# A graph layer computed as (A x) W instead of A (x W), in a pipelined two-layer graph kernel

## What was changed

The adjacency is applied to the scaled features first, with the features as the stationary operand and `adjT` moving 512 wide (`aggregate`); ScalarE copies the result to SBUF, and the product with the weights follows (`first_layer_out`). The bias is added in the VectorE step. The self loops are added by GpSimd on the four diagonal blocks of `adjT` in place; because the mask needs the adjacency without them, a DMA brings those blocks back (`restore_edges`), and `mask` waits for it. The load of x transposed is gone. Several steps change their place: a degree sum on ScalarE goes ahead of the exponentials, `mask` of slot 1 ahead of one norm, the hidden product of the third gate ahead of a transpose, and the short start has its products in another order.

```diff
-        xT = two("xT", [P, N])
+        aggT = two("aggT", [P, N])
         deg = two("deg", [P, NB])
         dinv = two("dinv", [P, NB])
-        yd = two("yd", [P, NB, D])
+        xd = z = two("xd", [P, NB, D])
...
+        self_loops = [bass.AP(tensor=v[:].tensor, offset=v[:].offset, ap=[list(v[:].ap[0]), [N + P, NB], [1, P]]) for v in adjT]
+        X1_BANK, MSG_BANK, Y1_BANK, AGG_BANK, Y_BANK = (4, 5), (4, 5), (0, 2), (4, 5), (4, 5)
...
+            def restore_edges(pair, s):
+
+                sync.wait_ge(agg_mm, after(pair, s))
+                edges = t["adjT"][bass.ds(pair * 2 + s, 1)]
+                sync.dma_start(self_loops[s], bass.AP(tensor=edges.tensor, offset=edges.offset, ap=[[N, P], [P * N + P, NB], [1, P]])).then_inc(restored[s], 16)
...
             def body(pair, par, first=False, last=False):
                 if not last:
                     load_degrees(pair + 1, 0, True)
-                    for s in range(2):
-                        load_features(pair + 1, s, True)
-                        load_nodes(pair + 1, s, True)
+                    load_nodes(pair + 1, 0, True)
+                    load_nodes(pair + 1, 1, True)
                     load_degrees(pair + 1, 1, True)
                     load_edges(pair + 1, 0, True)
                     load_edges(pair + 1, 1, True)
+                    restore_edges(pair + 1, 0)
                 if not first:
                     store(pair - 1, 0)
+                if not last:
+                    restore_edges(pair + 1, 1)
+                if not first:
                     store(pair - 1, 1)
...
-            def first_layer_in(pair, s):
-
-                pe.wait_ge(xT_in[s], loaded(pair))
+            def aggregate(pair, s):
+
+                pe.wait_ge(loops_ok, after(pair, s))
+                pe.wait_ge(xd_ok, after(pair, s))
+                for mb in range(NB):
+                    mm = nc.tensor.matmul(bank(AGG_BANK[s]), xd[s][:, mb, :], adjT[s][:, mb, :], start=mb == 0, stop=mb == NB - 1)
+                mm.then_inc(agg_mm, 1)
+
+            def first_layer_out(pair, s):
+                pe.wait_ge(agg_ok, after(pair, s))
                 for b in range(NB):
-                    mm = nc.tensor.matmul(bank(Y_BANK[s])[:, b * D:(b + 1) * D], xT[s][:, b * P:(b + 1) * P], w0T,
+                    mm = nc.tensor.matmul(bank(Y_BANK[s])[:, b * D:(b + 1) * D], aggT[s][:, b * P:(b + 1) * P], w0T,
                                           start=True, stop=True)
                 mm.then_inc(y_mm, 1)
-
-            def first_layer_adj(pair, s):
-                pe.wait_ge(adjT_in[s], loaded(pair))
-                pe.wait_ge(yd_ok, after(pair, s))
-                for nb in range(NB):
-                    for mb in range(NB):
-                        mm = nc.tensor.matmul(bank(ADJ_BANK[s])[:, nb * D:(nb + 1) * D], adjT[s][:, mb, nb * P:(nb + 1) * P],
-                                              yd[s][:, mb, :], start=mb == 0, stop=mb == NB - 1)
-                mm.then_inc(l0_mm, 1)
...
-                if not last:
-                    for s in range(2):
-                        first_layer_in(pair + 1, s)
                 gather(pair, 0)
                 if not last:
-                    first_layer_adj(pair + 1, 0)
-                    first_layer_adj(pair + 1, 1)
+                    aggregate(pair + 1, 0)
+                    aggregate(pair + 1, 1)
+                    first_layer_out(pair + 1, 0)
                 gather(pair, 1)
+                if not last:
+                    first_layer_out(pair + 1, 1)
                 if first:
                     pe.wait_ge(w_hi, GATE_WEIGHTS)
                     pe.wait_ge(w_lo, GATE_WEIGHTS)
                 gate(pair, par, 0, GATE_R, first)
+                gate_n_hidden(pair, par, 0, first)
                 if not last:
                     transpose_x1(pair + 1, 0)
                 gate(pair, par, 0, GATE_Z, first)
-                gates_n(pair, par, 0, first)
+                gate_n_input(pair, 0)
...
+            spare_products(11)
+            aggregate(0, 0)
+            spare_products(2)
             pe.wait_ge(first_in, 16)
-            first_layer_in(0, 0)
-            first_layer_adj(0, 0)
-            first_layer_in(0, 1)
-            spare_products(6)
+            first_layer_out(0, 0)
+            spare_products(14)
             transpose_x1(0, 0)
-            first_layer_adj(0, 1)
+            aggregate(0, 1)
+            first_layer_out(0, 1)
...
+            def aggregate_out(pair, s):
+                act.wait_ge(agg_mm, after(pair, s))
+                nc.scalar.activation(aggT[s][:], bank(AGG_BANK[s]), ACT.Copy).then_inc(agg_ok, 1)
...
                     new_state(pair - 1, 1)
+                if not last:
+                    degree(pair + 1, 0)
                 exps(pair, 0, first)
-                if not last:
-                    degree(pair + 1, 0)
                 exps(pair, 1, first)
                 message_out(pair, 0)
                 message_out(pair, 1)
                 if not last:
                     degree(pair + 1, 1)
-                if not first:
-                    out_norm(pair - 1, 0, False)
-                    out_norm(pair - 1, 1, False)
...
+                    aggregate_out(pair + 1, 0)
+                if not first:
+                    out_norm(pair - 1, 0, False)
+                if not last:
+                    aggregate_out(pair + 1, 1)
+                if not first:
+                    out_norm(pair - 1, 1, False)
+                gather_out(pair, 1)
+                if not last:
                     x1_norm(pair + 1, 0)
...
             def scale_in(pair, s):
                 dve.wait_ge(dinv_ok, after(pair, s))
+                dve.wait_ge(xN_in[s], loaded(pair))
+                nc.vector.tensor_tensor(xd[s][:], xN[s][:], dinv[s][:].unsqueeze(2).to_broadcast([P, NB, D]), ALU.mult).then_inc(xd_ok, 1)
+
+            def first_layer_out(pair, s):
                 dve.wait_ge(y_mm, after(pair, s))
-                nc.vector.tensor_tensor(yd[s][:], blocks(bank(Y_BANK[s])), dinv[s][:].unsqueeze(2).to_broadcast([P, NB, D]),
-                                        ALU.mult).then_inc(yd_ok, 1)
-
-            def first_layer_out(pair, s):
-                dve.wait_ge(l0_mm, after(pair, s))
-                dve.wait_ge(own_ok, after(pair, s))
                 for b in range(NB):
-                    i = nc.vector.scalar_tensor_tensor(z[s][:, b, :], bank(ADJ_BANK[s])[:, b * D:(b + 1) * D], dinv[s][:, b:b + 1],
-                                                       own[s][:, b, :], ALU.mult, ALU.add).then_inc(z_ok, 1)
+                    nc.vector.scalar_tensor_tensor(z[s][:, b, :], bank(Y_BANK[s])[:, b * D:(b + 1) * D], dinv[s][:, b:b + 1],
+                                                   b0_rep[:], ALU.mult, ALU.add).then_inc(z_ok, 1)
 
...
             def mask(pair, s):
                 dve.wait_ge(exp_ok, after(pair, s))
+                dve.wait_ge(restored[s], loaded(pair))
                 nc.vector.tensor_tensor(em[s], em[s], adjT[s][:], ALU.mult).then_inc(em_ok, 1)
...
                     second_norm(pair - 1, 0)
+                mask(pair, 1)
+                if not first:
                     second_norm(pair - 1, 1)
-                mask(pair, 1)
-                if not first:
                     second_shift(pair - 1, 0)
+                if not last:
+                    scale_in(pair + 1, 0)
+                if not first:
                     second_shift(pair - 1, 1)
                 combine_mixed(pair, 0)
                 if first:
                     weights_lo(CONV2_WEIGHTS, GATE_WEIGHTS)
                 combine_mixed(pair, 1)
                 if not last:
-                    scale_in(pair + 1, 0)
                     scale_in(pair + 1, 1)
                 xc_lo(pair, 0)
                 xc_lo(pair, 1)
@@ -979,10 +996,10 @@
                     first_layer_out(pair + 1, 0)
                     first_layer_sum(pair + 1, 0)
                     first_layer_norm(pair + 1, 0)
+                nm_lo(pair, 1)
+                if not last:
+                    first_shift(pair + 1, 0)
                     first_layer_out(pair + 1, 1)
-                    first_shift(pair + 1, 0)
-                nm_lo(pair, 1)
-                if not last:
                     first_layer_sum(pair + 1, 1)
...
-            def first_layer_own(pair, s, first):
-
-                pool.wait_ge(yd_ok, after(pair, s))
-                if not first:
-                    pool.wait_ge(farl_ok, after(pair - 1, s))
-                    pool.wait_ge(mixedl_ok, after(pair - 1, s))
-                nc.gpsimd.tensor_tensor(own[s], yd[s][:], dinv[s][:].unsqueeze(2).to_broadcast([P, NB, D]), ALU.mult).then_inc(scaled_ok, 1)
-                pool.wait_ge(scaled_ok, after(pair, s))
-                nc.gpsimd.tensor_tensor(own[s], own[s], b0_rep[:].unsqueeze(1).to_broadcast([P, NB, D]), ALU.add).then_inc(own_ok, 1)
+            def add_self_loops(pair, s):
+
```

(81 more changed lines are left out.)

## What the kernel has to compute

```python
adj_hat = adj + eye(N)
d = sum(adj_hat, axis=-1) ** (-0.5)
adj_norm = d[..., :, None] * adj_hat * d[..., None, :]
H = matmul(adj_norm, X)
out = relu(einsum('bnf,of->bno', H, W) + b)          # L0
x = layernorm(x + out)
...
msg = relu(x @ w_msg.T + b_msg)
A = exp(-dist) * mask            # mask is adj
x_nmp = einsum('bnm,bmd->bnd', A, msg)
...
r, z = sigmoid(gi_r + gh_r), sigmoid(gi_z + gh_z)
nn_ = tanh(gi_n + r * gh_n)
x = layernorm(x + (1 - z) * nn_ + z * x)
```

## Baseline

| what | value |
|---|---|
| median of 3 runs | 448.39 us (447.88 to 449.67) |
| the profiled execution: time, span | 448.64 us, 446.8 us |
| mean granted TensorE clock | 0.981 |
| busy: TensorE, VectorE, ScalarE, GpSimd | 419.8, 356.8, 258.0, 156.3 us |
| share of the chain that ended last: TensorE, VectorE, ScalarE, DMA | 81%, 5%, 4%, 4% |
| adjacency product: busy, instructions (two for each matmul) | 58.8 us, 512 |
| gather: busy, instructions | 57.4 us, 128 |

### Its profile

How to read it: one execution, slowest core, us unless ns; L and a number is a source line. 1 busy time by engine, 2 the same in 40 slices (tenths; PEclk the granted TensorE clock), 3 DMA queues, 4 the chain that set the end, 5 groups by cost and what they waited for, 6 DMA issues and landing times.

```text
span 446.8 us, 7944 instructions
## 1 busy us (share of the span) xinstructions
PE 419.8 (94%) x2648; PEld 354.6 (79%) x2648; DVE 356.8 (80%) x891; ACT 258.0 (58%) x526; POOL 156.3 (35%) x141
## 2 busy tenths in 40 slices
PE   8776989999999999999999999999999999999990
PEld 6665968899878988799878988799878988789570
DVE  2597867899868986899878987799878987799644
ACT  3346852757656673656646673666747673664533
POOL 2540015324622165323623165323713155321122
PEclk9896999999999999999999999999999999999997
DMA  7950090204810084203910074203920071000101
GB/s 260 370 195 23 11 384 7 73 0 151 290 57 23 1 289 160 72 1 132 310 51 23 0 292 154 70 0 111 313 69 24 0 276 52 0 0 1 47 1 48
DMA packets 37285, 48.52 MB, mean 109 GB/s; under 512 B 1552, under 2 KB 18576, under 8 KB 37136
## 3 DMA queue, kind: packets, MB, share of 16 engines
q1 hardware_dynamic: 37264, 48.25, 31.4%
HBM read 44.05 MB, written 4.19 MB: 108 GB/s over the span
## 4 chain that ended last, share of the span: by engine, by line
PE 81%; DVE 5%; ACT 4%; DMA 4%; issue 3%; POOL 1%; DVEq 0%; POOLq 0%; ACTq 0%
PE ps L312 16%; PE ps L313 16%; PE ps L314 16%; PE ps L329 11%; PE ps L420 10%; DMA adjN<-in_adjN 4%; PE ps L361 3%; PE ps L320 2%; ACT adjN L541 2%; PE ps L341 2%; PE ps L371 2%; PE ps L456 1%; PE ps L413 1%; POOL rstd L1113 1%; DVE stats L747 1%
## 5 line engine op out<-in xcount | busy, mean ns | idle before, releaser
L312 PE MATMUL ps<-sig_h,w2h 128*128 128x256 f32 x320 | 92.8, 290 | 1.0 <-issue 1.0
L313 PE MATMUL ps<-sig_l,w2h 128*128 128x256 f32 x320 | 90.8, 284 | 0.0
L314 PE MATMUL ps<-sig_h,w2l 128*128 128x256 f32 x320 | 90.7, 283 | 0.0
L1113 POOL TENSOR_TENSOR rstd<-rstd,neg_half 128x4 f32<-128x4 f32 x32 | 47.5, 1483 | 91.6 <-DVE rstd L753 91.6
L312 PEld LDWEIGHTS ps<-sig_h,w2h 128*128 128x128 f32 x320 | 60.6, 190 | 3.7 <-issue 3.4
L329 PEld LDWEIGHTS ps<-yd,adjT 128*128 128x128 f32 x512 | 58.3, 192 | 6.1 <-issue 3.5
L329 PE MATMUL ps<-yd,adjT 128*128 128x128 f32 x512 | 58.8, 275 | 2.3 <-DVE yd L763 2.3
L313 PEld LDWEIGHTS ps<-sig_l,w2h 128*128 128x128 f32 x320 | 60.4, 189 | 0.3
L314 PEld LDWEIGHTS ps<-sig_h,w2l 128*128 128x128 f32 x320 | 60.4, 189 | 0.0
L420 PE MATMUL ps<-em,msg 128*128 128x512 f32 x128 | 57.4, 592 | 0.0
L528 ACT ACTIVATE xN<-xN,shift,rstd 128x128 f32<-128x128 f32 x64 | 26.3, 483 | 52.3 <-DVE shift L758 52.3
(11 more groups left out here) (132 smaller groups left out, 936.8 us busy)
## 6 DMA issues: line engine op xcount, KB each, us to landing
adjT<-in_adjT SPq DMA_DIRECT2D x16, 1024.0 KB, 7.4
adjN<-in_adjN SPq DMA_DIRECT2D x15, 1024.0 KB, 5.6
xT<-in_xT SPq DMA_DIRECT2D x16, 256.0 KB, 5.7
xN<-in_xN SPq DMA_DIRECT2D x16, 256.0 KB, 2.8
out<-mixed SPq DMA_DIRECT2D x16, 256.0 KB, 2.4
em<-in_w2T SPq DMA_DIRECT2D x1, 1088.0 KB, 10.8
adjN<-in_adjN SPq DMA_DIRECT2D x2, 512.0 KB, 3.8
gate_tiles<-in_staged SPq DMA_DIRECT2D x1, 576.0 KB, 12.1
```

The costliest lines, as they stand in the source:

```text
L312: nc.tensor.matmul(o, wh, parts[0], start=start, stop=False)
L313: nc.tensor.matmul(o, wh, parts[1], start=False, stop=False)
L314: return nc.tensor.matmul(o, wl, parts[0], start=False, stop=stop)
L1113: nc.gpsimd.tensor_tensor(out_, src, neg_half[:, 0:out_.shape[1]], ALU.pow).then_inc(done, 1)
```

## Measured

New time over old: 1.0052, so slower.

| kernel | median | runs | ratio to the kernel before, 95% interval |
|---|---|---|---|
| before | 450.74 us | 20 | 1 |
| after | 452.69 us | 20 | 1.0052 (1.0032 to 1.0072) |

The change made the kernel slower by half a per cent. The ratio is worked out from all the runs with its interval and is not the quotient of the two medians, which is 1.0043. The 20 runs of before include the three shown further up. The profiled execution of after has a span of 451.9 us and that of before 446.8 us, a quick one among its runs, so the two traces lie further apart (5.1 us) than the medians (1.95 us).

What follows compares the result with a forecast made beforehand. TensorE was taken as the bound: 0.26 us less a pair, about 2 us over eight pairs, with the start's loss and the first pair's gain cancelling. Forecast 446.3 us, range 443.3 to 449.5; no base time was stated.

Steps and rivals of the forecast that it cites:

- The pairs: Middle of the run: TensorE bounds; two aggregations take 6.88 us against 7.14 us, 0.26 us less a pair, additions off the path.
- The first pair: First pair, 51.28 us before: wins back about 1.2 us, half its first layer no longer waiting behind the mixing sums.
- The start: Start of the program: copy and later weights push the second graph's scaling and tap sums about 1.2 us later.
- The rival named beforehand: Seven pairs: self loops or normalisation late, TensorE stands 0.8 us in each, giving 452 us; no separate chance given.

## Looking back

### Why the prediction was wrong

**The outcome and its main cause.** 446.3 us were predicted, 0.5% faster; the kernel became 0.5% slower (ratio 1.0052). The main cause is the start of the program, in which the first pair's first layer is computed with nothing to hide it. With the start alone put back to the old order, and all later pairs changed, the kernel took 446.39 us, 0.9908 of the kernel before. By the runs the change without its start is thus worth nine tenths of a per cent, and its start loses that and half a per cent more.

**The pairs: right.** The argument was that TensorE bounds them, that two aggregations of the gather's shape take 6.88 us instead of 7.14 us, and that what is added stays off the path. Measured: 6.87 us, 50.31 us a pair instead of 50.57 us, and no matmul of TensorE waiting for a self loop in any of them. The saving is small because both shapes move the same number of columns (64 instructions of 128 and 16 of 512). If what goes is a fixed cost of each instruction, 0.27 us over 48 fewer instructions is 5.6 ns each; that is an estimate, as no run parts it from the exchange of moving and stationary operand. The Trainium skill, "TensorE: Matmul & The Clock Gate", section "Wait — 56ns, not 53.3ns?", has a fixed cost of about 2.5 ns for each matmul behind the columns. The trace agrees that the columns are not all of it, and the estimate in this 32-bit case is about twice as large.

**The first pair: right.** It was to win back about 1.2 us, because half of the first layer no longer waits behind the mixing sums, and went from 51.28 to 50.23 us. In the trace of before, the adjacency product of that pair stood 1.30 us for the scaled features; after the change no product of it waits for an operand.

**The start: the step that failed.** The prediction said that in the start the copy and the later weights push the second graph's scaling and the tap sums behind it about 1.2 us later, which the first pair gives back. The term was sized far too small: the first row transposes came 7.24 us later. The scale factor came 4.8 us later (23.98 against 19.19 us), VectorE began the second graph's output step 5.3 us later, and the first convolution product 5.8 us later; the last 1.5 us is the half clock of the 15 matmul instructions behind that product, which the kernel with the old start had as well. What the estimate left out is what was serial in the first graph's path and hidden nowhere in an empty pipeline:

- TensorE's product with the adjacency started at 12.11 us instead of 10.03 us: it waits for the adjacency to land, at 10.7 us, and then for GpSimd's 1.27 us. In the old order the addition was no part of this path. (The adjacency itself landed 0.9 us earlier in the trace of before, at 9.7 us.)
- TensorE stood for 3.94 us ahead of it, and its granted clock was half, 1.2 of 2.4 GHz, for most of it: 5.34 us, against 3.81 us for the old product and 3.60 us with the gap filled by spare products.
- The copy, covered by two spare products, and the weights product came behind: 2.0 us until VectorE could start, where the old order had its weights product done before the scale factor was known.

Together 5.6 us (19.47 against 13.88 us at the first graph's output step).

**It is not one graph's path alone.** The start computes two graphs. With only the first put back to the old order the ratio was 1.0002, with only the second 1.0014, and with both 0.9908. The second graph has a path of the same kind, its adjacency landing at 23.2 us in the kernel with the first graph put back, then GpSimd, an aggregation, a copy and a product, and it ends at the same VectorE step. Moving the second graph's operands ahead in the queues left the ratio at 1.0048: the first graph's norm and transposes still stood ahead of that step, and by the move their copy ended 3.1 us later (30.8 instead of 27.7 us).

**The rival named beforehand** had the wrong place: TensorE standing 0.8 us for late operands in each of seven pairs, which gave 452 us. It stands for self loops 5.3 us in all, in the start. That the measured 452.69 us lies so near is luck.

**What stays open.** The share of the granted clock. Filling the gap ahead of the first aggregation with spare products gave a ratio of 1.0009, with an interval (0.9981 to 1.0036) that touches the change's own, and in that profile the low clock only moved to the second aggregation. The clock does not carry the gain of the pairs: at the same mean granted clock, 0.981, the runs with the old start took 445.6 to 447.0 us and those of the kernel before beside them 448.9 to 450.9 us. Open, too, is the size of that gain: of the 3.7 us between the medians of the kernel before (450.09 us) and the one with only the pairs changed (446.39 us), the spans of the two profiles show 1.9 us, and where the rest lies was not seen.

### What to carry to other kernels

A change that pays in the steady state has its price in the start, where it runs once: go through the filling of the pipeline as its own critical path, operation by operation, where nothing hides a copy, an addition or a low clock behind a wait. An order that suits the loop need not be the order of the first pass; here the old order in the start and the new one in the loop, in one kernel, was the fastest of all that ran. A reordering that shortens one path gained little here while a second path of nearly the same length ended at the same step, so put back each part alone and then both.

### What the hardware showed that was not expected

Scaling the second graph took VectorE 0.69 us in the old order and 1.75 us in the new one, for the same 128x512 elements. The input had moved from PSUM to SBUF. The timelines of VectorE and GpSimd in the kernel after:

```profile
24.99 1.75 DVE L780 TENSOR_TENSOR xd<-xN,dinv 128x512 f32<-128x512 f32 x1 [0.81 <-POOL dinv L1131]
```

```profile
24.92 1.26 POOL L1157 TENSOR_TENSOR gate_tiles<-em 128x512 f32<-128x512 f32 x1
```

VectorE's operation ends 0.56 us after GpSimd's. The same operation of the first graph, with GpSimd idle, took 0.69 us at 9.18 us, and in the kernel with the second graph of the start put back, its input again in PSUM, it took 0.69 us beside a running GpSimd operation:

```profile
23.04 1.26 POOL L1203 TENSOR_TENSOR gate_tiles<-em 128x512 f32<-128x512 f32 x1
23.10 0.69 DVE L812 TENSOR_TENSOR xd<-ps,dinv 128x512 f32<-128x512 f32 x1 [0.81 <-POOL dinv L1170]
```

The Trainium skill, "SBUF — State Buffer", section "SBUF: two separate sides", says that a VectorE operation with two inputs in SBUF and a GpSimd operation that reads SBUF shut each other out for a whole instruction. The trace agrees within a little: VectorE's operation ends 0.56 us behind GpSimd's, somewhat less than the 0.69 us that it takes alone. Its 1.75 us stand in the chain of the start shown above.
